# Two attention layers of a graph network: where the bias, the scaling and the normalisation are computed

## The chip, the cores and the metric

The kernel runs on one core of one Trainium2 chip. The metric is the device time of one execution in microseconds (us); the number quoted for a kernel is the median of several runs. A core has a matrix engine (TensorE, PE in the profile, its weight loads PEld), a vector engine (VectorE, DVE), an activation engine (ScalarE, ACT), a general engine that here mostly issues gathers (GpSimd, POOL) and a queue engine (SyncE, SP). Each works through its own list of instructions in order and waits on semaphores for the others.

## The reference, cut to what matters

The reference is a stack of four graph layers over 50,000 nodes with 128 features and 50,000 edges sorted by destination. Each layer ends in a residual sum and a layer norm. The change touches the first two:

```
# layer 1 (4 heads)
out = segment_sum(x_j * alpha) + conv_bias
out = relu(out)
out = proj(tanh(|out|) * out / |out|)          # one factor per row
x   = layernorm(x + out)
# layer 2 (1 head)
h   = x @ W
e   = leaky_relu(h@att_src [src] + h@att_dst [dst])
out = segment_sum(h[src] * softmax(e)) + bias
x   = layernorm(x + out)
```

In both layers every node also sends a message to itself, and the attention weights alpha of a node sum to one. So a bias added to every message of layer 2 comes out of the weighted sum as the same bias added once.

## The kernel before

In the names here "layer 1" is `phase_layer(g, 0, 4)` (in the code `first` is true) and "layer 2" is `phase_layer(g, 1, 1)` (`first` is false). Both are built by the same function.

The edges and nodes lie in 28 chunks (`ECHUNK`) of 128 partitions times 14 rows (`KC`, in the function `K`). One chunk is one unit, and the work on a unit is spread over four or five steps, so that in one step each engine works on several units at different stages. A lag says how many steps behind the first stage a stage runs: gathers at lag 0; scores, exponentials and the segmented running sum ("body") at lag 1; in layer 1 the activation of the aggregated rows ("middle") at lag 2; residual sum and statistics of the norm ("tail") at lag `LS`, 3 in layer 1 and 2 in layer 2; the product with the next layer's weights at lag `LO = LS + 1`. The order within a step is written by hand for each engine. The first steps are FILL, the last DRAIN.

ScalarE, layer 1, in a step: `raise_scores` (L1627, an exponential; VectorE needs it at once); `lift` (L1635 ReLU of 14 rows in one instruction, then 14 squares with a sum, L1640); two copies of transposed rows out of PSUM (L1696); `moved_half(u, 0)` (L1670, L1671: the first half of the product out of PSUM); `raise_merged` (L1631); `moved_half(u, 1)`, a store; the tanh (L1705), for which VectorE waits at L1933; `normalise` (L1657, 14 instructions, one per row, with a scale and a bias per partition) and its store.

ScalarE, layer 2: `raise_scores`, `ease` (L1647, 15 scaled copies); the copy of transposed rows (L1710); the ReLU on the product (L1713); `raise_merged`; the copy of the rows transposed back (L1721), a store; `normalise` (14 rows) and its store.

TensorE, layer 1: two half products of 7 matmuls each into the same PSUM tile `pm` (L1599; an fp32 matmul is two MATMUL records in the trace, so a half product is 14), the second after `moved_half(u, 0)` has emptied it; then 14 transposes of what `normalise` has written (L1620). Layer 2: the product (L1605, 4 matmuls of 448 columns, 8 records), 14 transposes back (L1610), then the 14 transposes of L1620.

VectorE holds everything else: the tail's residual sum in layer 1 is 14 `scalar_tensor_tensor` (L1787: row times activation factor `nf` plus residual); in layer 2 it is a bias sum over all 14 rows (L1789) and two times 14 instructions (L1792, L1797). `nf` itself comes from L1933 and L1934 late in the step before. L1809 or, in layer 2, L1815 is the first instruction behind the wait for ScalarE's exponentials (`raised`, `eased`). After each layer `phase_mend` repairs one row per partition with a short serial chain.

Of the kernel before, what the change touches and what calls it, by code (L numbers as in the profile page):

```python
# [58 lines left out]
LU = 4  # L59
# [103 lines left out]
class Program:  # L163


    def __init__(self, nc, ins, out, ctx):
# [38 lines left out]
        self.bias0 = self.sb("bias0", [P, D])  # L205
        self.bias1 = self.sb("bias1", [P, D])
        self.pbrow = self.sb("pbrow", [1, D])
        self.outb = self.sb("outb", [P, D])
# [68 lines left out]
def phase_weights(g):  # L277

    nc, ins = g.nc, g.ins
    with ExitStack() as ctx:  # L280
# [59 lines left out]
        with nc.Block() as block:  # L340
# [47 lines left out]
            def _(v):  # L388
# [12 lines left out]
                for n in range(2):  # L401
# [4 lines left out]
                    own.wait()  # L406
                own.mark(nc.vector.tensor_copy(g.bu1[:, 0:1], bu1[:, :]))
                own.mark(nc.vector.memset(g.bc[:, :], 0.0))
                own.wait()
# [987 lines left out]
def lth(i, u):  # L1397

    return i * LU + (u + 1)
# [22 lines left out]
def phase_layer(g, layer, heads):  # L1422
# [11 lines left out]
    LS = 3 if first else 2  # L1434
    LO = LS + 1
    table = g.own0 if first else g.t1
    owned = g.own0s if first else g.t1
# [3 lines left out]
    with ExitStack() as ctx:  # L1441
# [59 lines left out]
        rooted = g.sem(pre + "rooted")  # L1501
        eased = g.sem(pre + "eased")
        joined = g.sem(pre + "joined")
        tanhed = g.sem(pre + "tanhed")
# [17 lines left out]
        with nc.Block() as block:  # L1522
# [62 lines left out]
            @block.tensor  # L1585
            def _(pe):
                mm = nc.tensor.matmul
                for i, part in lunits(pe):
                    for t in lsteps(part, LO):
                        for u in step(part, t, LO):  # L1590
                            if first:
                                for a in range(2):
                                    n = i * (2 * LU) + 2 * u + a
                                    pe.wait_ge(copied, n + 3)

                                    pe.wait_ge(moved, n + 1)
                                    for q in range(H):
                                        o = pm[:, q // 3, (q % 3) * out_w:(q % 3 + 1) * out_w]
                                        last = mm(o, xt[a][:, q * P:(q + 1) * P], g.w1aug[:, :], start=True, stop=True)  # L1599
                                    last.then_inc(product, 1)  # L1600
                            else:
                                pe.wait_ge(copied, lth(i, u) + 1)
                                pe.wait_ge(biased, lth(i, u))
                                for a in range(4):
                                    last = mm(pm[:, a, 0:HALF], g.projw[:, :], xt[:, a * HALF:(a + 1) * HALF],  # L1605
                                              start=True, stop=True)
                                last.then_inc(product, 1)
                                pe.wait_ge(biased, lth(i, u) + 1)
                                for q in range(K):
                                    last = nc.tensor.transpose(tile_of(pt, q), flat3(hf)[:, q * P:(q + 1) * P], g.ident[:, :])  # L1610
                                last.then_inc(back, 1)
                        for u in step(part, t, LS):
                            pe.wait_ge(normed, lth(i, u))

                            if first:
                                pe.wait_ge(copied, i * (2 * LU) + 2 * u + 2)
                            else:
                                pe.wait_ge(moved, lth(i, u))
                            for q in range(K):
                                last = nc.tensor.transpose(tile_of(pt, q), xn[u % 2][:, q, :], g.ident[:, :])  # L1620
                            last.then_inc(turned, 1)

            @block.scalar
            def _(act):
# [25 lines left out]

                def normalise(u):
                    act.wait_ge(shifted, lth(i, u))
                    if not (part == FILL and u < 2):
                        act.wait_ge(xstored[u % 2], lfill(i, u - 2, 2) * 16)
                        act.wait_ge(turned, lth(i, u))
                    for k in range(K):
                        last = nc.scalar.activation(xn[u % 2][:, k, :], ob[u % NO][:, k, :], ACT.Identity,  # L1657
                                                    bias=sh[u % 2][:, k:k + 1],
                                                    scale=rt[(u + LS) % 2][:, 0, k:k + 1])
                    last.then_inc(normed, 1)  # L1660
                    act.wait_ge(normed, lth(i, u))
                    act.dma_start(state_rows(g.x[layer + 1], i * LU + u), xn[u % 2][:, :, :]).then_inc(xstored[u % 2], 16)
# [20 lines left out]
                for i, part in lunits(act):  # L1683
                    for t in lsteps(part, LO):
                        for u in step(part, t, 1):
                            raise_scores(u)
                            if not first:
                                ease(u)
                        if first:
                            for u in step(part, t, 2):  # L1690
# [15 lines left out]
                        else:  # L1706
# [10 lines left out]
                            for u in step(part, t, LO):  # L1717
                                act.wait_ge(back, lth(i, u))
                                if not (part == FILL and u < 2):
                                    act.wait_ge(tstored[u % 2], lfill(i, u - 2, 2) * 16)  # L1720
                                nc.scalar.copy(tr[u % 2][:, :, :].rearrange("p k d -> p (k d)"), flat3(pt)[:, 0:K * P]  # L1721
                                               ).then_inc(moved, 1)
                                store_rows(u, lth(i, u) + 1)
                        for u in step(part, t, LS):
                            normalise(u)
                for b in range(2):
# [4 lines left out]
            def _(v):  # L1731
# [21 lines left out]
                for i, part in lunits(v):  # L1753
                    for t in lsteps(part, LS):
# [25 lines left out]
                        for u in tail:  # L1780
# [4 lines left out]
                            if first:  # L1785
                                for k in range(K):
                                    own.mark(stt(o[:, k, :], o[:, k, :], nf[:, k:k + 1], xu[:, k, :], ALU.mult, ALU.add))  # L1787
                            else:
                                own.link(tt(xu[:, :, :], xu[:, :, :],  # L1789
                                            g.bias1[:, :].unsqueeze(1).to_broadcast([P, K, D]), ALU.add))  # L1790
                                for k in range(K):
# [139 lines left out]
                        for u in middle:  # L1931
                            v.wait_ge(tanhed, lth(i, u))
                            own.link(nc.vector.tensor_scalar(nt[:, :], nt[:, :], MAX_NORM, None, ALU.min))  # L1933
                            own.link(tt(nf[:, :], nt[:, :], root[:, 1, :], ALU.mult))  # L1934
                        if first:
# [12 lines left out]
def phase_mend(g, layer, heads):  # L1948
# [9 lines left out]
    with ExitStack() as ctx:  # L1958
# [42 lines left out]
        with nc.Block() as block:  # L2001
# [22 lines left out]
            def _(pe):  # L2024
                pe.wait_ge(normed, 1)
                nc.tensor.transpose(pt[:, 0:P], xn[:, :], g.ident[:, :]).then_inc(turned, 1)
                pe.wait_ge(copied, 1)
                last = nc.tensor.matmul(pm[:, 0:out_w], xt[:, :], g.w1aug[:, :] if first else g.projw[:, :],
                                        start=True, stop=first)
                if not first:  # L2030
# [22 lines left out]
            def _(v):  # L2053
# [40 lines left out]
                else:  # L2094
                    own.link(tt(x[:, :], x[:, :], se[:, 0:D], ALU.add))
                    own.link(tt(x[:, :], x[:, :], g.bias1[:, :], ALU.add))
                    own.link(tt(ob[:, :], ob[:, :], x[:, :], ALU.add))
# [1022 lines left out]
```

## Time and profile before

| | us |
|---|---|
| median of 3 runs | 6543.43 (6539.59 to 6543.6) |
| the profiled execution's own time | 6534.31 |
| its span, first to last instruction | 6532.6 |
| layer 1, 23 steady steps | 1172.99 to 1809.48 |
| layer 2, 24 steady steps | 2036.26 to 2610.21 |

The profiled execution is 9 us shorter than the median of the timed runs. The span is divided into phases one after another; the two layers take about a quarter of it, and the two phases of a recurrent network and a message phase behind them, which the diff does not touch, take most of the rest. Steady steps are counted from one group of transposes (L1620) to the next.

### The profile page before, as it was taken

To read this page: it belongs to the slowest core of one execution; us is meant where nothing else is said; L and a number is where in the kernel's file an instruction comes from. 1 tells how busy PE (TensorE), PEld (TensorE's weight loads), DVE (VectorE), ACT (ScalarE), POOL (GpSimd) and SP (SyncE) were. 2 spreads that over 40 slices of the span, in tenths; PEclk is the share of its full clock that TensorE was granted. 3 is DMA by queue.
4 is the path that set the end of the run, shared out by engine and by line. 5 is a ranking of instruction groups with operands and counts; after the bars stand their busy time and mean duration, and the time that the engine had idled before them with its cause. 6 is when DMAs were issued, how large, how long until landed. Compare 5 with 4: busy or idle time off the path is not lost. (4 is left out here: it accounts for less than half of the span.)

```text
span 6532.6 us, 64959 instructions
## 1 busy us (share of the span) xinstructions
PE 4369.1 (67%) x15481; PEld 2568.7 (39%) x15481; DVE 5100.4 (78%) x12778; ACT 2668.5 (41%) x5657; POOL 3531.1 (54%) x3057
## 2 busy tenths in 40 slices
PE   0123320333323444499999998999999996988886
PEld 0023310332322222255555554555555553544443
DVE  5768884999958999477777775899999994777775
ACT  2337751555535666222222222233333333444443
POOL 0007776777717665344444440666666644777776
PEclk9567765556565666699999999999999998999998
DMA  4227764767736776244444442444444434666663
GB/s 85 75 56 192 194 173 113 212 213 215 215 107 205 243 244 227 99 140 137 137 138 138 138 138 102 129 138 138 138 138 138 138 117 147 192 186 182 185 184 108
DMA packets 784850, 1011.16 MB, mean 155 GB/s; under 512 B 110593, under 2 KB 621252, under 8 KB 783130
## 3 DMA queue, kind: packets, MB, share of 16 engines
q1 hardware_dynamic: 552242, 567.62, 29.4%
q0 software_dynamic: 96208, 213.87, 11.5%
q10 hardware_dynamic: 136080, 226.42, 10.2%
q14 instruction: 243, 1.99, 0.1%
q8 instruction: 77, 1.26, 0.1%
HBM read 652.65 MB, written 354.98 MB: 154 GB/s over the span
## 5 line engine op out<-in xcount | busy, mean ns | idle before, releaser
L2469 PE MATMUL r_pm<-r_hm,r_w 128*128 128x448 f32 x3584 | 1369.1, 540 | 1.8 <-DVE r_at L2665 1.8
L2424 POOL DMA_INDIRECT r_r<-hr,r_idx x784 | 1017.4, 1298 | 305.1 <-issue 214.0
L2619 DVE SCALAR_TENSOR_TENSOR r_hm<-r_types,r_ht 128x896 f32<-128x896 f32 x896 | 1039.1, 1195 | 141.2 <-PE r_pm L2469 102.0
L2469 PEld LDWEIGHTS r_pm<-r_hm,r_w 128*128 128x128 f32 x3584 | 674.0, 191 | 629.2 <-issue 615.2
L1620 PE MATMUL y_pt<-ident,y_xn 128*128 128x128 f32 x784 | 181.7, 424 | 794.1 <-ACT y_xn L1657 794.1
L1154 POOL DMA_INDIRECT own0s<-q_r,place_i x392 | 393.9, 1005 | 550.7 <-DVEq L1380 439.6
L1566 POOL DMA_INDIRECT y_r<-own,y_idx x392 | 522.9, 1334 | 119.5 <-issue 119.5
L2820 POOL DMA_INDIRECT out<-f_xn,f_odx x392 | 411.8, 1050 | 127.5 <-issue 119.1
L1566 POOL DMA_INDIRECT y_r<-t,y_idx x392 | 412.8, 1053 | 119.4 <-issue 118.5
L1620 PEld LDWEIGHTS y_pt<-ident,y_xn 128*128 128x128 f32 x784 | 159.6, 226 | 807.6 <-ACT y_xn L1657 807.6
L2812 POOL DMA_INDIRECT f_r<-x,f_idx x392 | 391.3, 998 | 143.2 <-issue 118.2
L2420 POOL COPY r_idx<-from_ii 128x7 int32 (+1 forms) x112 | 50.0, 446 | 695.1 <-PE r_px L2461 523.4
L2446 PE MATMUL r_pa<-r_kept_at,wih 128*128 128x448 f32 x896 | 376.5, 543 | 8.9 <-ACT r_rg L2569 8.9
L2446 PE MATMUL r_pa<-r_h,whh 128*128 128x448 f32 x896 | 374.4, 540 | 0.0
L2435 POOL TENSOR_TENSOR r_rs<-r_ve,mhalf 128x7 f32<-128x7 f32 x56 | 125.6, 2242 | 410.6 <-DVE r_ve L2640 410.6
L1181 PE MATMUL q_pm<-w0aug,q_xt 128*128 128x138 f32 x784 | 146.7, 341 | 288.3 <-ACT q_xt L1191 288.3
L2555 ACT ACTIVATE r_hy<-r_h 128x896 f32<-128x896 f32 x112 | 106.5, 951 | 559.6 <-DVE r_h L2653 559.6
L1599 PE MATMUL y_pm<-w1aug,y_xt 128*128 128x130 f32 x784 | 167.1, 395 | 227.2 <-ACT y_xt L1696 194.7
L2625 DVE TENSOR_TENSOR r_rg<-r_rg,r_pb 128x896 f32<-128x896 f32 x112 | 121.8, 1087 | 247.3 <-PE r_pb L2446 247.3
L1657 ACT ACTIVATE y_xn<-y_ob,y_sh,y_rt 128x128 f32<-128x128 f32 x784 | 307.2, 479 | 15.5 <-ACT y_tr L1721 13.3
L2574 ACT ACTIVATE r_z<-r_pa,gb 128x896 f32<-128x896 f32 x112 | 112.8, 1007 | 396.0 <-PE r_pa L2446 396.0
L2569 ACT ACTIVATE r_rg<-r_pa,gb 128x896 f32<-128x896 f32 x112 | 112.8, 1007 | 388.8 <-PE r_pa L2446 388.3
(539 smaller groups left out, 10589.0 us busy)
## 6 DMA issues: line engine op xcount, KB each, us to landing
r_lines<-lin SPq DMA_DIRECT2D x112, 896.0 KB, 6.4
f_lines<-lin SPq DMA_DIRECT2D x56, 1344.0 KB
states<-y_r SPq DMA_DIRECT2D x56, 952.0 KB, 9.1
x<-y_xn ACTq DMA_DIRECT2D x56, 896.0 KB, 5.6
r_types<-lin SPq DMA_DIRECT2D x112, 448.0 KB, 4.0
y_se<-own0s SPq DMA_DIRECT2D x28, 959.0 KB, 7.4
own<-q_r SPq DMA_DIRECT2D x98, 266.0 KB, 5.2
t<-y_tr ACTq DMA_DIRECT2D x28, 924.0 KB, 4.0
```

Source lines behind the costliest of these rows:

```text
L1154: pool.indirect_dma_start(out=g.own0s, out_offset=bass.IndirectOffsetOnAxis(ap=g.place_i[:, b * S + q:b * S + q + 1], axis=0), in_=r[b % 2 ...
L1181: last = nc.tensor.matmul(pm[m % 2][:, q // 2, o:o + ROW0 + 1], xt[m % 2][:, q * P:(q + 1) * P], g.w0aug[:, :], start=True, stop=True)
L1566: pool.indirect_dma_start(out=r[u % 4][:, k + 1, 0:width], out_offset=None, in_=table, in_offset=bass.IndirectOffsetOnAxis(ap=idx[u % 4][: ...
L1599: last = mm(o, xt[a][:, q * P:(q + 1) * P], g.w1aug[:, :], start=True, stop=True)
L1620: last = nc.tensor.transpose(tile_of(pt, q), xn[u % 2][:, q, :], g.ident[:, :])
L1657: last = nc.scalar.activation(xn[u % 2][:, k, :], ob[u % NO][:, k, :], ACT.Identity, bias=sh[u % 2][:, k:k + 1], scale=rt[(u + LS) % 2][:, ...
L2424: pool.indirect_dma_start(out=r[u % 4][:, q, :], out_offset=None, in_=g.hr[n], in_offset=bass.IndirectOffsetOnAxis(ap=idx[u % 4][:, q:q + ...
L2446: last = mm(bank[:, a, 0:HALF], wt[:, k * D:(k + 1) * D], tile[:, a * HALF:(a + 1) * HALF], start=start, stop=stop)
L2469: last = mm(pm[:, a, 0:HALF], w[:, k, :], hm[:, k, a * HALF:(a + 1) * HALF], start=(k == 0), stop=(k == TYPES - 1))
L2619: nc.vector.scalar_tensor_tensor(hm[:, k, :], types[u % 2][:, 0, :], float(k), ht[u % 2][:, :], ALU.is_equal, ALU.mult).then_inc(masked, 1)
L2812: pool.indirect_dma_start(out=r[u % 4][:, q, :], out_offset=None, in_=g.x[3], in_offset=bass.IndirectOffsetOnAxis(ap=idx[u % 4][:, q:q + 1 ...
L2820: pool.indirect_dma_start(out=g.out, out_offset=bass.IndirectOffsetOnAxis(ap=odx[u % 4][:, q:q + 1], axis=0), in_=xn[u % 2][:, q, :], in_o ...
```

## The change

Layer 2: the sum with the bias (L1789, and one instruction in `phase_mend`) goes. In its place TensorE, in layer 1, adds the bias to the product that layer 2 reads: before each product matmul a matmul of a 128x128 tile of ones with `biasm` (the bias in row 0, zeros elsewhere). `normalise` of a unit is split: rows 0 to 7 at the end of the step as before, rows 8 to 13 and the store in the next step, behind `ease`; the transposes follow there, at the head of TensorE's step. Layer 1: ScalarE multiplies the 14 rows by `nf` (`scale_rows`, new, behind the tanh and ahead of `normalise`), and VectorE's residual sum becomes one plain sum over all rows.

```diff
+                own.link(nc.vector.memset(g.biasm[:, :], 0.0))
+                own.mark(nc.vector.tensor_copy(g.biasm[0:1, 0:D], g.bias1[0:1, :]))
...
+    SPLIT = 8
...
             def _(pe):
+                def turn_rows(u):
+                    pe.wait_ge(normed, lth(i, u))
+                    if first:
+                        pe.wait_ge(copied, i * (2 * LU) + 2 * u + 2)
+                    else:
+                        pe.wait_ge(moved, lth(i, u))
+                    for q in range(K):
+                        last = nc.tensor.transpose(tile_of(pt, q), xn[u % 2][:, q, :], g.ident[:, :])
+                    last.then_inc(turned, 1)
                 for i, part in lunits(pe):
                     for t in lsteps(part, LO):
+                        if not first:
+                            for u in step(part, t, LO):
+                                turn_rows(u)
                         for u in step(part, t, LO):
...
-                                        last = mm(o, xt[a][:, q * P:(q + 1) * P], g.w1aug[:, :], start=True, stop=True)
+                                        mm(o, g.ones[:, :], g.biasm[:, :], start=True, stop=False)
+                                        last = mm(o, xt[a][:, q * P:(q + 1) * P], g.w1aug[:, :], start=False, stop=True)
...
-                        for u in step(part, t, LS):
-                            (the waits and transposes of turn_rows)
+                        if first:
+                            for u in step(part, t, LS):
+                                turn_rows(u)

             def _(act):
+                def scale_rows(u):
+                    act.wait_ge(factor, lth(i, u))
+                    for k in range(K):
+                        last = nc.scalar.activation(ob[u % 4][:, k, :], ob[u % 4][:, k, :], ACT.Copy, scale=nf[:, k:k + 1])
+                    last.then_inc(scaled, 1)
+
-                def normalise(u):
+                def normalise(u, some):
...
-                    for k in range(K):
+                    for k in some:
...
+                def store_normed(u):
                     act.wait_ge(normed, lth(i, u))
                     act.dma_start(state_rows(g.x[layer + 1], i * LU + u), xn[u % 2][:, :, :]).then_inc(xstored[u % 2], 16)
...
                             raise_scores(u)
                             if not first:
                                 ease(u)
+                        if not first:
+                            for u in step(part, t, LO):
+                                normalise(u, range(SPLIT, K)).then_inc(normed, 1)
+                                store_normed(u)
...
+                        if first:
+                            for u in step(part, t, 2):
+                                scale_rows(u)
                         for u in step(part, t, LS):
-                            normalise(u)
+                            if first:
+                                normalise(u, range(K)).then_inc(normed, 1)
+                                store_normed(u)
+                            else:
+                                normalise(u, range(SPLIT))

             def _(v):
...
-                                for k in range(K):
-                                    own.mark(stt(o[:, k, :], o[:, k, :], nf[:, k:k + 1], xu[:, k, :], ALU.mult, ALU.add))
+                                v.wait_ge(scaled, lth(i, u))
+                                own.mark(tt(o[:, :, :], o[:, :, :], xu[:, :, :], ALU.add))
                             else:
-                                own.link(tt(xu[:, :, :], xu[:, :, :],
-                                            g.bias1[:, :].unsqueeze(1).to_broadcast([P, K, D]), ALU.add))
...
-                            own.link(tt(nf[:, :], nt[:, :], root[:, 1, :], ALU.mult))
+                            if not (part == FILL and u == 0):
+                                v.wait_ge(scaled, lth(i, u - 1))
+                            tt(nf[:, :], nt[:, :], root[:, 1, :], ALU.mult).then_inc(factor, 1)
```

`phase_mend` changes alike: one more matmul with the ones after layer 1, the bias sum gone after layer 2.

## Rows read from the trace of the kernel before

**Rows 1.** The page's first line.
```profile
span 6532.6 us, 64959 instructions
```

**Rows 2.** Busy time by engine in the steady steps of layers 1 and 2.
```profile
core 0: us, PE busy (x) PEld busy (x) DVE busy (x) ACT busy (x) POOL busy (x), PEclk, DMA share, GB/s
1172.99:1809.48 636.49, 214.05 (x966) 193.44 (x966) 604.79 (x2347) 353.54 (x1196) 454.24 (x340) 0.59 0.70 214
2036.26:2610.21 573.95, 261.56 (x864) 165.25 (x864) 525.79 (x2572) 367.00 (x816) 383.83 (x350) 0.64 0.69 238
```

**Rows 3.** Timeline, one step of layer 1: start us, us, engine, line.
```profile
1416.49 0.21 ACT L1705 ACTIVATE y_nt<-y_nm 128x14 f32<-128x14 f32 x1 [1.53 <-DVE y_nm L1918]
1416.62 5.48 ACT L1657 ACTIVATE y_xn<-y_ob,y_sh,y_rt 128x128 f32<-128x128 f32 x14
...
1418.92 0.17 DVE L1934 TENSOR_TENSOR y_nf<-y_nt,y_rt 128x14 f32<-128x14 f32 x1
...
1425.88 3.76 DVE L1787 SCALAR_TENSOR_TENSOR y_ob<-y_ob,y_nf,y_x 128x128 f32<-128x128 f32 x14
1426.00 0.26 ACT L1627 ACTIVATE y_e<-y_e 128x64 f32<-128x64 f32 x1 [3.90 <-DVE y_e L1777]
...
1429.86 0.17 DVE L1809 CAST y_origin<-y_r 128x14 int32<-128x14 f32 x1 [0.22 <-DVE y_ob L1787]
...
1432.91 3.40 PE L1599 MATMUL y_pm<-w1aug,y_xt 128*128 128x130 f32 x14 [7.51 <-ACT y_xt L1696]
```

**Rows 4.** Timeline of layer 1: half products and drain.
```profile
1492.96 1.80 PE L1599 MATMUL y_pm<-w1aug,y_xt 128*128 128x130 f32 x14 [1.16 <-ACT y_tr L1671]
...
1849.42 3.37 PE L1599 MATMUL y_pm<-w1aug,y_xt 128*128 128x130 f32 x14 [1.16 <-ACT y_tr L1671]
...
1854.67 0.17 DVE L1934 TENSOR_TENSOR y_nf<-y_nt,y_rt 128x14 f32<-128x14 f32 x1
```

**Rows 5.** Timeline, one step of layer 2.
```profile
2323.49 3.25 PE L1620 MATMUL y_pt<-ident,y_xn 128*128 128x128 f32 x14 [7.73 <-ACT y_xn L1657]
...
2328.51 1.63 ACT L1710 COPY y_xt<-y_pt 128x1792 f32<-128x1792 f32 x1
...
2330.19 5.88 PE L1605 MATMUL y_pm<-y_xt,projw 128*128 128x448 f32 x8 [3.44 <-ACT y_xt L1710]
...
2336.10 1.75 ACT L1713 ACTIVATE y_hf<-y_pm,projb 128x1792 f32<-128x1792 f32 x1 [5.96 <-PE y_pm L1605]
...
2338.79 0.17 DVE L1896 TENSOR_TENSOR y_den<-y_r,y_e 128x14 f32<-128x14 f32 x1
...
2341.73 2.02 DVE L1789 TENSOR_TENSOR y_x<-y_x,bias 128x1792 f32<-128x1792 f32 x1
2341.84 5.49 ACT L1657 ACTIVATE y_xn<-y_ob,y_sh,y_rt 128x128 f32<-128x128 f32 x14 [0.49 <-ACT y_tr L1721]
...
2347.75 0.21 ACT L1627 ACTIVATE y_e<-y_e 128x16 f32<-128x16 f32 x1 [0.42 <-ACT y_xn L1657]
2348.00 4.49 ACT L1647 ACTIVATE y_r<-y_r,y_e 128x128 f32<-128x128 f32 x15
2352.39 1.63 ACT L1710 COPY y_xt<-y_pt 128x1792 f32<-128x1792 f32 x1
2352.52 0.16 DVE L1815 TENSOR_TENSOR y_e<-y_e,y_dn 128x1 f32<-128x1 f32 x1 [1.05 <-ACT y_r L1647]
```

**Rows 6.** Timeline of TensorE, drain of layer 2.
```profile
2639.10 5.02 PE L1605 MATMUL y_pm<-y_xt,projw 128*128 128x448 f32 x8 [1.74 <-ACT y_xt L1710]
...
2660.43 6.29 PE L1605 MATMUL y_pm<-y_xt,projw 128*128 128x448 f32 x8 [1.74 <-ACT y_xt L1710]
```

**Rows 7.** Granted clock (PEclk, share of full speed) in three stretches.
```profile
2018.65:2024.85 6.20, 6.20 (x8) 2.52 (x8) 6.20 (x35) 0.00 (x0) 4.67 (x6) 0.50 0.21 53
2024.85:2031.68 6.83, 1.89 (x15) 1.51 (x14) 6.04 (x43) 4.60 (x6) 5.23 (x6) 1.00 0.68 201
1314.88:1318.29 3.41, 0.00 (x0) 0.00 (x0) 3.38 (x15) 3.08 (x11) 2.80 (x3) 1.00 1.08 266
```

More of the change, by code:

```diff
@@ L206, in __init__ @@
         self.bias1 = self.sb("bias1", [P, D])
+        self.biasm = self.sb("biasm", [P, D + 2])
         self.pbrow = self.sb("pbrow", [1, D])
@@ L1502, in phase_layer @@
         eased = g.sem(pre + "eased")
+        factor = g.sem(pre + "factor")
+        scaled = g.sem(pre + "scaled")
         joined = g.sem(pre + "joined")
@@ L1611, in _ @@
                                 last.then_inc(back, 1)
-                        for u in step(part, t, LS):
[L1613 to L1621, printed above, removed]
+                        if first:
+                            for u in step(part, t, LS):
+                                turn_rows(u)
             @block.scalar
@@ L1659, in normalise @@
                                                     scale=rt[(u + LS) % 2][:, 0, k:k + 1])
-                    last.then_inc(normed, 1)
+                    return last
+                def store_normed(u):
                     act.wait_ge(normed, lth(i, u))
@@ L2027, in _ @@
                 pe.wait_ge(copied, 1)
+                if first:
+                    nc.tensor.matmul(pm[:, 0:out_w], g.ones[:, :], g.biasm[:, :], start=True, stop=False)
                 last = nc.tensor.matmul(pm[:, 0:out_w], xt[:, :], g.w1aug[:, :] if first else g.projw[:, :],
-                                        start=True, stop=first)
+                                        start=not first, stop=first)
                 if not first:
@@ L2095, in _ @@
                     own.link(tt(x[:, :], x[:, :], se[:, 0:D], ALU.add))
-                    own.link(tt(x[:, :], x[:, :], g.bias1[:, :], ALU.add))
                     own.link(tt(ob[:, :], ob[:, :], x[:, :], ALU.add))
```

## The prediction

> **What bounds the kernel now.** I read the span first [rows 1], then the windows of the two layers [rows 2], then the timeline of one step of each [rows 3, 5]; the phases behind them are untouched and I leave them at their time. A step of layer 1 takes 636.49 / 23 = 27.67 us, one of layer 2 573.95 / 24 = 23.91 us. VectorE is busy 604.79 of 636.49 us (95%) in layer 1 and 525.79 of 573.95 (92%) in layer 2 [rows 2]. The share alone says "take work off VectorE", so the question is what comes last in each step when VectorE is faster.
>
> In layer 1 VectorE sets the step: ScalarE idles 3.90 us for VectorE's scores before L1627 and 1.53 us before its tanh [rows 3]; VectorE's own gap at L1809 is 0.22 us. In layer 2 it is the other way round: VectorE idles 1.05 us before L1815 because `ease` (L1647) ends late, and ScalarE does so because its whole step is one chain with TensorE: copy L1710, product, ReLU L1713 (ScalarE had idled 5.96 us for the product), transposes back, copy, 14 rows of `normalise`, exponential, `ease`, and L1710 again 23.88 us later [rows 5]. Only the transposes (3.25 us) lie beside that chain, under L1627 and `ease`. So layer 2 is bound by the chain ScalarE - TensorE, not by VectorE.
>
> **Layer 1, part by part.** VectorE: 14 instructions of L1787 in 3.76 us [rows 3] become one sum of 128x1792, the shape and operation of L1789, 2.02 us [rows 5]: -1.74 us a step, if VectorE still sets it.
>
> ScalarE: 14 scaled copies of one row each. L1647 is the same instruction, 15 in 4.49 us, 0.30 us each [rows 5]: +4.2 us a step. ScalarE has room for that in sum (353.54 / 23 = 15.4 us busy [rows 2]), but not where it stands. `scale_rows` waits for `nf`, which L1934 gives at 1419.09; `normalise` had started at 1416.62, 2.5 us earlier [rows 3], and is queued behind it, and behind that the exponential L1627 for which VectorE waits at L1809.
>
> (The Trainium skill, "ScalarE: Activation LUTs", section "Rules for kernel authors", says of plain multiplications and sums to use VectorE, not ScalarE. The rows agree as to cost, 4.2 us gained by ScalarE against 1.74 us saved; by that rule alone the transfer loses wherever ScalarE is last.)
>
> TensorE: each half product doubles from 14 to 28 records. Its granted clock is at one of two levels, 1.2 GHz (0.50) or 2.4 GHz (1.00) [rows 7]. A half takes 3.40 us at the lower [rows 3] and 1.80 at the upper [rows 4]; doubled, less one matmul's latency counted once, about 6.6 and 3.45 us. Call the new halves d0 and d1.
>
> Now ScalarE's step has no slack left; it is one loop, each length from rows:
> - L1627 at 1426.00 to the first half product at 1432.91: 6.91 us (ReLU, squares, copies between) [rows 3]
> - d0, then 1.16 us (copy of the half out of PSUM) and d1 [rows 4]
> - end of the second half (1849.42 + 3.37 = 1852.79) to the end of L1934 (1854.84): 2.05 us, the drain step in which VectorE already waits for the tanh [rows 4]
> - L1934 to `scale_rows` 0.05, 14 rows 4.20, then from the start of `normalise` to L1627 5.91 (2341.84 to 2347.75 [rows 5]): 10.16 us
>
> Sum 20.28 + d0 + d1. At the upper level throughout (3.45 twice) 27.2 us; then L1934 comes at its old place, 1419.09, which is 17.1 us after L1809 (1429.86 - 27.85 = 1402.01), and with 10.16 and 0.28 for L1627 the step is 27.5: no gain. At the lower level throughout (6.6 twice) 33.5. The clock rises in the midst of unbroken work: 6.20 us after its start in the first product of layer 2 [rows 7], and in the drain a product of the same size took 5.02 us against 6.29 [rows 6], so a rise some 3.5 us in. I take 4.5 us: d0 = 4.5 + 2.1 / 2 = 5.6; d1, right behind it, at the upper level, 3.5 (after a rise the level held for 6.83 us [rows 7]). The step becomes 29.4 us, +1.7. 25 steps have all stages: **+42 us**. VectorE's saving turns into a wait at L1809 and L1933.
>
> Drain: in the three last steps ScalarE is last already [rows 4]. One has `scale_rows` (+4.2) and two longer halves (+2.2), two have longer halves alone (+3.3 each): **+13 us**.
>
> **Layer 2, part by part.** VectorE: L1789 goes, -2.02 us [rows 5]. It is not on the chain; VectorE's wait of 1.05 us at L1815 grows to about 3. Price of the saving: 0.
>
> The split of `normalise` takes 6 rows (6 x 0.39 = 2.35 us) from ahead of L1627 to behind `ease`; ScalarE does the same 14 rows a step. But the transposes, which wait for the last row, no longer lie under L1627 and `ease`: L1710 now waits for them. The chain: `ease` 4.40, 6 rows 2.35, semaphore 0.05, transposes 3.25, copy to product 1.74 [rows 6], product d, 0.03, from L1713 to `normalise` 5.74 (2336.10 to 2341.84), 8 rows 3.1, L1627 0.25 [rows 5] = 20.9 + d. Before it was 18.0 + 5.88. With d unchanged the step would be 26.8 us, +2.9.
>
> What works against that is the clock: product and transposes are now 1.74 us apart instead of 3.44. After some of layer 1's 3.25 us transposes the clock stood at 2.4 GHz (the third row of [rows 7]). In the drain, where the gap is 1.74 already, the product took 5.02 and 6.29 us [rows 6]. All 8 records at the upper level would take about 3.2 (half of 6.29, rounded up for latency), so d lies between 3.2 and 6.3 and the step between 24.1 and 27.2. A step near 24 us nearly repeats the place of the rise in the block (the product took 5.88 in step after step before [rows 5]), so I expect runs of steps with d at 3.2 and now and then one at 5 to 6: mean 3.7, step 24.6, +0.7. Over 26 steps **+18 us**. A gain would need transposes at the upper level too (3.25 to 1.75, -1.3 us a step); but TensorE idles over 12 us before them (chain above), and they ran at the lower level in every steady step; I exclude it.
>
> The exponential L1631 now comes behind L1713, at 9.1 + d after `ease`; VectorE's L1896 waits for it. From L1896 to L1815 VectorE needs 13.73 - 1.05 - 2.02 = 10.66 us [rows 5], so it is ready at 20 + d: 1 us before the chain, close, still hidden.
>
> Two moved queues: ScalarE's store of `xn` is issued behind the 6 rows, under the transposes; gathers and SP queue only get more time, as the steps grow. `phase_mend` and the weights: two more matmul records and one vector instruction less, +1 us.
>
> **Sum.** 42 + 13 + 18 + 1 = +74 us: the profiled execution from 6534.3 to 6608. The median of the runs shown is 9 us above it, so I predict 6543.4 + 74 = **6617 us**.
>
> **Rivals.**
> 1. *VectorE sets both layers* (other side). If ScalarE's loop were shorter than VectorE's, layer 1 would win 1.74 x 25 = 43 us and layer 2, down to ScalarE's present pace, nothing or up to 2.02 x 26 = 52. For it: 95% and 92% busy. Against: the loops above. It decides if the new halves together take under 5.6 us (20.28 + 5.6 = 25.9), which even the upper level (6.9) does not give, or if `scale_rows` could run before L1934. Layer 1's part alone with layer 2 as forecast: 6543 - 43 + 18 = 6518; with both 6450. Chance 6%.
> 2. *Upper clock level everywhere.* Twice the work keeps TensorE at 2.4 GHz: layer 1 27.5 (-4 us in all), drain +6, layer 2 24.1 (+6): about 6552, within 0.2%. For it: second halves of 1.80 us; against: the first half begins behind idle TensorE. (The Trainium skill, "TensorE: Matmul & The Clock Gate", part 1, says the throttled state is the default and activity releases it, so more work can pay for itself; the rows agree that both levels occur.) Chance 8%.
> 3. *Layer 2's products stay slow*, as in the drain (mean of 5.02 and 6.29: 5.65): step 26.6, +2.7 x 26 = 70 instead of 18, 6669 us. Chance 16%.
> 4. *Both halves of layer 1 stay low* (33.5): +145 us, over 6700. Against: work of 6.6 us on end saw a rise in every case. Chance 2%.
>
> My own case has 68%. Its own range is 6585 to 6645 (d0 between 4.9 and 6.6, layer 2 between +0.2 and +1.5 a step). The range 6560 to 6665 takes in most of case 2's neighbourhood and the lower part of case 3. No change that can be told is 0.2%, 13 us; faster 0.06, same 0.06, slower 0.88.
>
> **What would show it.** Layer 1's L1809 some 29.4 us apart, with idle time at L1809 put down to L1627 and at L1933 to the tanh; `scale_rows` starting right behind L1934 and L1657 behind it; half products of about 5.6 and 3.5 us. Layer 2: ScalarE's L1710 waiting 3.3 us for L1620, product records at 2.4 GHz in most steps, L1815 idle about 1 us, steps at 24 to 25 with some near 26.5. A layer-1 step under 27 us, or a layer-2 step under 23.9, would refute the loops.

## The result, and the profile after

The changed kernel takes 6611.77 us (median of 4, 6611.35 to 6615.22) against 6541.51 (median of 4, 6539.02 to 6543.6): ratio 1.0108, 95% interval 1.0092 to 1.0124, or +70 us. The prediction was 6617, +74 us.

The profiled execution of the changed kernel took 6615.22 us and its span is 6613.5. Busy time of each engine in 23 steady steps of layer 1, which answers to [rows 2]:

```profile
core 0: us, PE busy (x) PEld busy (x) DVE busy (x) ACT busy (x) POOL busy (x), PEclk, DMA share, GB/s
1158.45:1825.83 667.38, 278.68 (x1610) 261.29 (x1610) 566.36 (x2047) 450.33 (x1518) 453.53 (x351) 0.70 0.65 203
```

A step of layer 1 takes 667.38 / 23 = 29.02 us instead of 27.67, and VectorE, 95% busy before, is 85% busy: 24.6 us a step instead of 26.3. The work left VectorE as meant, and the step grew all the same. One step of layer 1 on ScalarE (start us, us, engine, line), with the lines that answer to [rows 3]. In the changed kernel L1667 is `scale_rows`, L1676 `normalise`, L1640 `raise_scores` (the exponential for the scores), L1644 `raise_merged`, L1691 the copy of a half product out of PSUM and L1730 the tanh:

```profile
1403.43 0.81 ACT L1691 COPY y_tr<-y_pm 128x780 f32<-128x780 f32 x1 [5.34 <-PE y_pm L1619]
...
1404.30 0.31 ACT L1644 ACTIVATE y_e<-y_e 128x112 f32<-128x112 f32 x1
1407.96 0.81 ACT L1691 COPY y_tr<-y_pm 128x780 f32<-128x780 f32 x1 [3.35 <-PE y_pm L1619]
...
1409.34 0.21 ACT L1730 ACTIVATE y_nt<-y_nm 128x14 f32<-128x14 f32 x1 [0.40 <-ACT y_tr L1692]
1410.01 4.20 ACT L1667 ACTIVATE y_ob<-y_ob,y_nf 128x128 f32<-128x128 f32 x14 [0.45 <-DVE y_nf L1966]
1414.11 5.48 ACT L1676 ACTIVATE y_xn<-y_ob,y_sh,y_rt 128x128 f32<-128x128 f32 x14
...
1419.99 0.26 ACT L1640 ACTIVATE y_e<-y_e 128x64 f32<-128x64 f32 x1 [0.40 <-ACT y_xn L1676]
```

The same step on VectorE (L1819 is the residual sum, L1839 the first instruction behind the wait for `raise_scores`, L1963 the one behind the tanh, L1926 the one behind `raise_merged`):

```profile
1404.64 0.22 DVE L1926 TENSOR_TENSOR y_den<-y_r,y_e 128x56 f32<-128x56 f32 x1 [0.92 <-ACT y_e L1644]
...
1409.59 0.17 DVE L1963 TENSOR_SCALAR y_nt<-y_nt 128x14 f32<-128x14 f32 x1 [1.35 <-ACT y_nt L1730]
...
1416.62 2.02 DVE L1819 TENSOR_TENSOR y_ob<-y_ob,y_x 128x1792 f32<-128x1792 f32 x1
1420.28 0.18 DVE L1839 CAST y_origin<-y_r 128x14 int32<-128x14 f32 x1 [1.64 <-ACT y_e L1640]
```

ScalarE no longer waits for VectorE before L1640 (3.90 us in [rows 3]) but goes from one thing straight to the next, or waits for TensorE: 5.34 and 3.35 us for the two half products. VectorE now waits three times in this step: 0.92 us for L1644, stuck behind the first half (a wait that 12 of the 23 steps have); 1.35 us for the tanh, behind the second; 1.64 us at L1839 for the exponential behind `normalise`. The residual sum is one instruction of 2.02 us, as costed.

Layer 2: ScalarE, TensorE and VectorE in one of the quick steps, answering to [rows 5], and first of TensorE's lines a slow product from another step. L1735 is the copy of transposed rows, L1738 the ReLU on the product, L1660 `ease`, L1601 the transposes, L1625 the product, L1845 VectorE's first instruction behind the wait for `ease`:

```profile
2445.07 2.40 ACT L1676 ACTIVATE y_xn<-y_ob,y_sh,y_rt 128x128 f32<-128x128 f32 x6
...
2450.81 1.65 ACT L1735 COPY y_xt<-y_pt 128x1792 f32<-128x1792 f32 x1 [3.34 <-PE y_pt L1601]
2455.83 1.75 ACT L1738 ACTIVATE y_hf<-y_pm,projb 128x1792 f32<-128x1792 f32 x1 [3.37 <-PE y_pm L1625]
...
2461.57 3.19 ACT L1676 ACTIVATE y_xn<-y_ob,y_sh,y_rt 128x128 f32<-128x128 f32 x8 [0.49 <-ACT y_tr L1746]
2464.66 0.20 ACT L1640 ACTIVATE y_e<-y_e 128x16 f32<-128x16 f32 x1
2464.89 4.49 ACT L1660 ACTIVATE y_r<-y_r,y_e 128x128 f32<-128x128 f32 x15
2469.28 2.40 ACT L1676 ACTIVATE y_xn<-y_ob,y_sh,y_rt 128x128 f32<-128x128 f32 x6
```

```profile
2401.86 5.50 PE L1625 MATMUL y_pm<-y_xt,projw 128*128 128x448 f32 x8 [1.74 <-ACT y_xt L1735]
...
2447.53 3.25 PE L1601 MATMUL y_pt<-ident,y_xn 128*128 128x128 f32 x14 [12.36 <-ACT y_xn L1676]
2452.51 3.27 PE L1625 MATMUL y_pm<-y_xt,projw 128*128 128x448 f32 x8 [1.74 <-ACT y_xt L1735]
```

```profile
2445.20 0.16 DVE L1845 TENSOR_TENSOR y_e<-y_e,y_dn 128x1 f32<-128x1 f32 x1 [1.07 <-ACT y_r L1660]
```

ScalarE's copy L1735 waits 3.34 us for the transposes, which before lay under other work. The product takes 3.27 us in three steps of four and 5.50 in the fourth, instead of 5.88 in step after step. From one step to the next the lengths are 24.21, 24.22, 24.11 and 26.45 us in turn.

Where the time went, from ScalarE's first exponential of layer 1 on (profiled executions, us):

| stretch | before | after | difference |
|---|---|---|---|
| first to last exponential, layer 1 | 738.30 | 771.08 | +32.8 |
| from there to the first one of layer 2 (drain, repair) | 149.95 | 170.58 | +20.6 |
| first to last exponential, layer 2 | 647.35 | 661.51 | +14.2 |
| the rest behind it | 3922.0 | 3926.8 | +4.7 |

That is 72 us. The last row takes in layer 2's own drain and repair. Layer 1 itself begins 8.6 us later than in the trace of before (1083.57 against 1074.97), in phases of which the diff touches only the setup of `biasm`. The ten variants below have that setup too and begin layer 1 between 1077 and 1081 us. Against the changed kernel's 1083.6, code that is the same up to there differs by 6 us from one execution to another. So most of the 8.6 us can be scatter, which no run separates from the setup; with it the two profiled times differ by 81 us, and the medians by 70.

### The profile page after: what moved, and what is told of

The parts are those of the page before. It is cut to its first block and busy times, and to the rows that moved or that the text cites. A ratio compares the mean times of both kernels' runs of the same rounds, so it can differ in the third digit from the quotient of the medians.

```text
span 6613.5 us, 66566 instructions
## 1 busy us (share of the span) xinstructions
PE 4408.6 (67%) x16267; PEld 2642.8 (40%) x16267; DVE 4999.1 (76%) x12387; ACT 2784.3 (42%) x6049; POOL 3513.3 (53%) x3057
## 5 line engine op out<-in xcount | busy, mean ns | idle before, releaser
L1601 PE MATMUL y_pt<-ident,y_xn 128*128 128x128 f32 x784 | 181.1, 424 | 971.4 <-ACT y_xn L1676 971.4
L1572 POOL DMA_INDIRECT y_r<-own,y_idx x392 | 506.1, 1291 | 119.5 <-issue 119.5
L1601 PEld LDWEIGHTS y_pt<-ident,y_xn 128*128 128x128 f32 x784 | 159.5, 226 | 983.6 <-ACT y_xn L1676 983.6
L1676 ACT ACTIVATE y_xn<-y_ob,y_sh,y_rt 128x128 f32<-128x128 f32 x784 | 309.6, 479 | 15.5 <-ACT y_tr L1746 13.2
L1618 PE MATMUL y_pm<-biasm,ones 128*128 128x130 f32 x784 | 194.3, 337 | 138.8 <-ACT y_xt L1721 106.3
```

What stands on the lines that cost most here:

```text
L1572: pool.indirect_dma_start(out=r[u % 4][:, k + 1, 0:width], out_offset=None, in_=table, in_offset=bass.IndirectOffsetOnAxis(ap=idx[u % 4][: ...
L1618: mm(o, g.ones[:, :], g.biasm[:, :], start=True, stop=False)
```

## The experiments

The change has three edits: the scaled copies on ScalarE (S), the bias as a product in place of VectorE's sum (B), the split of `normalise` in layer 2 (P). The runs switch them one by one, in copies of the changed kernel; the diffs below are cut to what matters. Each time is compared with the kernel before on the same chip, whose median was 6536.61 us for e1, e2, e4 and e5, 6535.56 for e3, e6, e8 and e9, and 6538.38 for e7 and e10. "Step 1" and "step 2" are mean steady steps of the two layers (which steps are taken moves step 1 by less than 0.1 us), "drain" the second row of the table above. Line numbers of the variants differ from both kernels; the text names what a line is.

| run | edits | median us | ratio (95%) | step 1 | step 2 | drain |
|---|---|---|---|---|---|---|
| before | | | 1 | 27.67 | 23.9 | 150.0 |
| e1 | S | 6530.60 | 0.9991 (0.9982 to 1.0000) | 27.22 | 23.9 | 157.1 |
| e2 | B | 6542.19 | 1.0008 (0.9999 to 1.0017) | 27.65 | 23.9 | 162.3 |
| e3 | P | 6555.61 | 1.0030 (1.0019 to 1.0042) | 27.68 | 24.75 | 150.5 |
| e4 | S, B | 6585.14 | 1.0076 (1.0062 to 1.0090) | 29.01 | 23.9 | 168.5 |
| e5 | B, P | 6564.56 | 1.0047 (1.0033 to 1.0061) | 27.62 | 24.75 | 159.2 |
| after | S, B, P | 6611.77 | 1.0108 (1.0092 to 1.0124) | 29.01 | 24.75 | 170.6 |
| e6 | S, copies late | 6518.81 | 0.9974 (0.9963 to 0.9985) | 26.86 | 23.9 | 155.7 |
| e7 | S late, B, P | 6589.01 | 1.0073 (1.0056 to 1.0089) | 28.46 | 24.75 | 167.7 |
| e8 | B, `normalise` in the wait | 6469.71 | 0.9898 (0.9881 to 0.9914) | 27.61 | 21.04 | 161.0 |
| e9 | S late, `normalise` in the wait | 6501.30 | 0.9945 (0.9928 to 0.9962) | 26.87 | 23.05 | 158.8 |
| e10 | S, B, P at row 13 | 6607.05 | 1.0104 (1.0088 to 1.0121) | 29.02 | 24.75 | 168.4 |

**e1, scaling alone.** Against the kernel before:

```diff
+                        if first: for u in step(part, t, 2): scale_rows(u)     # ahead of normalise
-                                    own.mark(stt(o[:, k, :], o[:, k, :], nf[:, k:k + 1], xu[:, k, :], ALU.mult, ALU.add))
+                                v.wait_ge(scaled, lth(i, u)); own.mark(tt(o, o, xu, ALU.add))
```

> Layer 1's part on ScalarE alone (14 scaled copies there, one plain sum on VectorE); bias sum and normalisation as before. Theory (ScalarE's loop, 20.28 us plus the two half products, and never below 27.5 because the scaled copies wait for the factor): the halves stay at 3.4 and 1.8 to 3.4 us, so a step of layer 1 takes 27.5 us against 27.67, the three drain steps about 4 us more, layer 2 unchanged at 23.9: no change, 6541 us, ratio 1.000. Rival (VectorE sets the step): 1.74 us a step less, 25.9 us, -43 us, ratio 0.993. Rival (the copies on ScalarE cost by themselves, whatever the product): +1 us a step or more, ratio 1.004 or above.

Measured: -6 us, with an interval that touches 1; step 1 27.22. Of 1.74 us taken off VectorE 0.45 arrive. Waits over 23 steps of layer 1 (engine, line, waited for: us in total, times, longest), of `scale_rows` for the factor and of VectorE for `raise_scores`:

```profile
ACT y_ob L1674 <- DVE y_nf L1989: 37.8, 23, 2.4
DVE y_origin L1861 <- ACT y_e L1647: 35.6, 22, 1.6
```

ScalarE waits 1.6 us a step for the factor, and VectorE then 1.6 us for the exponential: the rest of the saving has gone into that wait. The rivals of -43 us and of +1 us a step fall. The step also came out under the 27.5 us that I had called its floor. That floor used 17.1 us for VectorE's way from L1809 to L1934, read from one step; in 14 steps of the kernel before it takes 16.7 to 17.1, 16.9 in the mean, which puts the floor at 27.3.

**e2, bias as a product alone.** Against the kernel before:

```diff
+                                        mm(o, g.ones[:, :], g.biasm[:, :], start=True, stop=False)
-                                own.link(tt(xu, xu, g.bias1 (broadcast), ALU.add))     # layer 2
```

> The bias as a product alone: doubled half products in layer 1, no bias sum in layer 2; scaling on VectorE and normalisation as before. Theory: in layer 1 ScalarE still idles for VectorE, the halves of 5 to 6 and 3.4 us end before the factor is due, so the step stays 27.7 us and only the drain grows (about 9 us); in layer 2 the 2.02 us saved on VectorE turn into idle time at the wait for ease, step 23.9. About 6550 us, ratio 1.001. Rival (VectorE sets layer 2): up to -1 to -2 us a step, -28 to -50 us, ratio 0.993 to 0.997. Rival (the product is on the path by itself): +1.5 us a step, ratio 1.007.

Measured: +6 us, with an interval that reaches 1; step 1 and step 2 unchanged, the drain 12 us longer. Layer 2, VectorE's wait for `ease` over 23 steps, first the kernel before, then e2:

```profile
DVE y_e L1815 <- ACT y_r L1647: 23.1, 23, 1.2
```

```profile
DVE y_e L1867 <- ACT y_r L1667: 70.7, 23, 3.5
```

(70.7 - 23.1) / 23 = 2.07 us more waiting a step: the bias sum of 2.02 us has become idle time. VectorE did not set layer 2.

**e4, scaling and bias product.** The changed kernel without the split:

```diff
-                        if not first: normalise(u, range(SPLIT, K)) ... ; turn_rows(u) at LO
+                            normalise(u, range(K)); turn_rows(u) at LS, as before
```

> The changed kernel with the split of the normalisation undone (scaling on ScalarE and bias as a product stay). Theory: layer 1 as in the changed kernel, steps of 28.46 and 29.56 us in turn (mean 29.0), drain about 15 to 20 us longer than before; layer 2 back at 23.9. About 6594 us, ratio 1.008: the two edits, each free alone, cost together 1.35 us a step. Rival (the split, not layer 1, makes most of the loss): ratio 1.003 or below. Rival (effects add up): the sum of the two single runs.

Measured: +49 us. The two edits cost -6 and +6 us singly; together they cost 49. The steps alternate between 28.46 and 29.56 us as in the changed kernel, and there ScalarE's wait for the factor, 1.6 us a step in e1, is down to 0.45. This is the signature of a loop with slack: each edit uses up slack, and only the second finds none.

**e5, bias product and split.** The changed kernel with the scaling back on VectorE (the reverse of the diff of e1).

> The changed kernel with the scaling back on VectorE (bias as a product and split stay). Theory: layer 1 back at 27.7 us a step (drain some 9 us longer), layer 2 as in the changed kernel, three steps of 24.2 and one of 26.4 in turn, mean 24.75, +0.85 a step, about +20 us. About 6568 us, ratio 1.004. Rival (layer 2 is what costs): ratio 1.009 or more. Rival (the split is free because the clock pays for the transposes): ratio 1.001.

Measured: +28 us, step 1 27.62, step 2 24.75. So of the 70 us of the change 28 hang on B and P and the other 42 on adding S to them. P simply adds up: 20 us alone (e3), 22 beside B (e5 against e2), 22 beside S and B (the change against e4). S and B do not add up.

**e3, split alone.** The kernel before with the split, the transposes at the head of TensorE's step; the bias sum stays.

```diff
-                            normalise(u)
+                            normalise(u, range(SPLIT))          # rows 8 to 13 behind ease, one step later
```

> The split of the normalisation alone; VectorE's bias sum stays in layer 2, layer 1 as before. Theory: the chain of layer 2 is 20.9 + d after the end of ease, but VectorE, whose exponential comes late, is ready only at 20.0 + 2.0 + d = 22.0 + d, so now VectorE ends last and the 2.02 us of the bias sum are on the path: steps of about 25.2 us with some longer, 1 us more than in the changed kernel; about +45 us, ratio 1.007. Rival (the chain with TensorE alone sets the step): as with the bias product, 24.75 us, +20 us, ratio 1.003.

Measured: +20 us, step 2 24.75: the rival was right and I was not. I had reckoned that VectorE, ready about 1 us after `ease`, would end last and lengthen the step. It is late by that much: in most steps it comes to this point 1.13 us after `ease` has ended, and does not wait. But before L1948 (the instruction behind `raise_merged`) it is idle again, in two steps of e3

```profile
2401.54 0.18 DVE L1948 TENSOR_TENSOR y_den<-y_r,y_e 128x14 f32<-128x14 f32 x1 [3.36 <-ACT y_e L1651]
...
2425.75 0.18 DVE L1948 TENSOR_TENSOR y_den<-y_r,y_e 128x14 f32<-128x14 f32 x1 [1.13 <-ACT y_e L1651]
```

Over the steady steps this idle time is 0.6 to 3.5 us. Being late at one wait cost nothing, since VectorE was early again at the next, and ScalarE waited for nothing of VectorE's in the whole of layer 2's steady steps. Whether an engine is on the loop is decided over a whole step, not at one semaphore.

**e10, the split at row 13.**

```diff
-    SPLIT = 8
+    SPLIT = 13
```

> The changed kernel with the split of normalise at row 13, so that one row instead of six stands behind ease. Theory: the chain of layer 2 holds all 14 rows, the transposes and the product wherever the split is, so the steps stay at 24.2 and 26.4 us, mean 24.75; within 3 us of the changed kernel, ratio to the kernel before 1.011. Rival (the cost of the split is the rows that delay the copy behind ease): five sixths of it go, 24.0 us a step, -18 us, ratio 1.008.

Measured: ratio 1.0104, step 2 24.75 as with row 8. How many rows are split off does not matter. What both splits have, and the kernel before had not, is ScalarE's wait of 3.3 us for the transposes.

**e6 and e7, the scaled copies behind `normalise`.** e6 is e1 and e7 the changed kernel with

```diff
-                        scale_rows(u)
                         normalise(u); store_normed(u)
+                        scale_rows(u)
```

> As the run with the scaling alone, but ScalarE's 14 scaled copies stand behind normalise instead of ahead of it. Theory: normalise no longer waits for the factor, ScalarE's loop is 6.9 + 3.4 + 1.2 + 1.8 to 3.4 + 1.5 + 5.9 + 4.2 = 25 to 26.5 us, and VectorE at 25.9 waits up to 0.8 us for the scaled rows: 26.3 to 26.8 us a step against 27.67, -25 to -30 us, drain +4; about -22 us, ratio 0.9965. Rival (it is ScalarE's added 4.2 us that matter, not their place): as the run with the scaling alone, -6 us, ratio 0.999.

> The changed kernel with ScalarE's scaled copies behind normalise in layer 1. Theory: with the doubled half products ScalarE's work and waits are one closed loop, 6.9 + 5.5 + 1.2 + 3.4 + 1.5 + 5.9 + 4.2 = 28.6 to 28.8 us, and the place of the copies saves only the wait for the factor (0.3 us a step): some 8 us less than the changed kernel, ratio to the kernel before 1.0095. Rival (the place alone was the fault, as the run without the bias product might suggest): layer 1 at 26.9 us a step, -53 us, ratio 1.003.

Measured: e6 -17 us (step 26.86, expected 26.3 to 26.8), e7 +51 us instead of +70 (step 28.46, expected 28.6 to 28.8). Without the bias product the place of the copies is worth 0.36 us a step against e1. In e7 it is about 0.55 us a step (19 us in the medians) where I had said 0.3 (8 us). In the changed kernel 0.67 us pass from the tanh to the copies (1409.34 to 1410.01), in which VectorE makes the factor; in e7 `normalise` follows the tanh after 0.12:

```profile
1426.15 0.21 ACT L1737 ACTIVATE y_nt<-y_nm 128x14 f32<-128x14 f32 x1 [0.40 <-ACT y_tr L1699]
1426.27 5.49 ACT L1683 ACTIVATE y_xn<-y_ob,y_sh,y_rt 128x128 f32<-128x128 f32 x14
```

The step stays far above 26.9, the value of the rival, so with B present it is the length of the loop that counts.

**e8 and e9, a version that beats both.** ScalarE idles 5.96 us a step in layer 2 while TensorE makes the product [rows 5]. Here all 14 rows of `normalise` move there, one step later, and the product and what follows one step later too. e8 has the bias product and VectorE's scaling, e9 the bias sum and the late copies of e6.

```diff
-    LO = LS + 1
+    LN = LS + 1 if not first else LS
+    LO = LN + 1
...
                                 nc.scalar.copy(xt[:, :], flat3(pt)[:, 0:K * P]).then_inc(copied, 1)
+                            for u in step(part, t, LN):
+                                normalise(u, range(K)).then_inc(normed, 1)
+                                store_normed(u)
+                            for u in step(part, t, LO):
                                 act.wait_ge(product, lth(i, u) + 1)
...
-                            normalise(u)                        # layer 2, at the end of ScalarE's step
...
-                            for u in step(part, t, LS): turn_rows(u)
+                            for u in step(part, t, LN): turn_rows(u)
```

> A version meant to beat both. Layer 1 with the bias as a product, scaling on VectorE; layer 2 without the bias sum, and all 14 rows of normalise moved one step later, to where ScalarE waits 5.96 us for the product (product one step later too). Theory: the chain ScalarE - TensorE of layer 2 falls from 23.9 by 5.9 to 18.0 us, VectorE's 20.8 us or GpSimd's 15 gathers (some 21 us) set the step: 21.2 us, 26 times -2.7 = -70 us; one more step of fill or drain +19, drain of layer 1 +6: -45 us, ratio 0.993. Rival (moving the rows only moves the wait, VectorE or gathers were as close as the chain): ratio 0.998 to 1.003.

> The same move of normalise in layer 2, but with VectorE's bias sum kept, and layer 1 with the scaled copies behind normalise and no bias product. Theory: layer 1 26.6 us a step (-25 us), layer 2 set by VectorE at 22.9 us (-26 us), one more step +19, drain +4: -28 us, ratio 0.9957; the 2.02 us of the bias sum now do count in layer 2, so it is slower there than the run with the bias product by about 1.7 us a step. Rival: no dependence of layer 2 on the bias sum (same step as in that run).

Measured: e8 -66 us, ratio 0.9898, step 2 21.04; e9 -34 us, step 2 23.05. Both moved further than expected: the additional step of the pipeline cost less than the 19 us that I had set for it. It falls into the stretch behind layer 2's last exponential, and that is 2.8 us longer in e8 and 3.9 in e9 than in the trace of before. Layer 2 of e8, ScalarE in one step (`normalise`, the ReLU on the product, `raise_merged`), and what GpSimd waits for in 24 steps:

```profile
2300.31 5.50 ACT L1683 ACTIVATE y_xn<-y_ob,y_sh,y_rt 128x128 f32<-128x128 f32 x14
...
2306.76 1.75 ACT L1750 ACTIVATE y_hf<-y_pm,projb 128x1792 f32<-128x1792 f32 x1 [0.96 <-PE y_pm L1632]
2311.32 0.23 ACT L1651 ACTIVATE y_e<-y_e 128x28 f32<-128x28 f32 x1 [2.80 <-DVE y_e L1940]
```

```profile
POOL y_r L1578 <- issue: 100.9, 331, 0.3
...
POOL y_tl L1591 <- issue: 7.3, 24, 0.3
```

`normalise` fills the wait (0.96 us of it left), ScalarE now waits 2.80 us for VectorE, and GpSimd waits for nothing but its own 0.3 us between gathers, 15 a step. VectorE waits for no other engine either, so both are at the bound in e8, and this run does not tell which of the two would give way first. And the bias sum, worth nothing in e2, is worth 2.0 us a step between e9 and e8: in both ScalarE waits for VectorE, and in e9 VectorE has 2.02 us more to do.

## Why the prediction came out as it did

- *Layer 1's loop, 20.28 + d0 + d1.* Right in mechanism and nearly in size. Halves of 4.96 and 6.05 us in turn (mean 5.5; said 5.6) and 3.37 (said 3.5) give 29.15; measured 29.01, said 29.4. The halves come in two sizes, of which the one figure taken is nearly the mean. The factor in the loop, the copies behind it, VectorE's waits at L1839 and L1963 are in the trace as written. What VectorE saved went into those waits.
- *25 steps, +42 us.* Mis-sized: +32.8. The term was 1.7 us a step and measured 1.34, because the three small overestimates (d0, d1, and 0.14 in the constant) add up.
- *Drain, +13 us.* Mis-sized the other way: +20.6. Singly, S adds 7.2 us there, where 4.2 had been priced, and B 12.4 (9.2 to 12.4 in the three runs with B and without S), where 2.2 + 3.3 + 3.3 = 8.8 had been. The price of B took halves of 3.4 us before; in the last two units before three of the four took 1.80 or 1.83, and doubling these cost more: the six halves of the last three units take 27.1 us in e2 against 15.6. What S costs beyond its 4.2 us of copies was not followed up. From the kernel before:

```profile
1868.67 1.80 PE L1599 MATMUL y_pm<-w1aug,y_xt 128*128 128x130 f32 x14 [1.16 <-ACT y_tr L1671]
...
1881.76 1.83 PE L1599 MATMUL y_pm<-w1aug,y_xt 128*128 128x130 f32 x14 [0.99 <-ACT y_xt L1696]
1884.75 1.80 PE L1599 MATMUL y_pm<-w1aug,y_xt 128*128 128x130 f32 x14 [1.16 <-ACT y_tr L1671]
```

- *Layer 2's bias sum, price of the saving 0.* Shown by e2: step unchanged and 2.07 us more idle.
- *Layer 2's chain, 20.9 + d.* With d 3.27 it gives 24.2, with 5.50 26.4; measured 24.2 and 26.45. The mean of 24.6 was said, 24.75 came; +18 us said, +14.2 measured from first to last exponential. The 24 steady intervals are 17.5 us longer together; the first three of the layer came 3.3 us shorter than before (70.1 against 73.4), which the sum did not have. The pattern of some quick steps and then a slow one was as described. e10 shows that the number of rows split off does not make the cost; the wait of 3.3 us for the transposes is in the trace.
- *VectorE 1 us ahead of the chain in layer 2.* In the changed kernel it waits 1.07 us for `ease`, so this holds. What I drew from it for e3, that 2 us more would put VectorE on the path, was wrong: it also has idle time at the instruction behind `raise_merged` (L1926 in the changed kernel).
- *The rivals.* VectorE as the bound of both layers: e1 and e2 refute it, though 95% and 92% busy spoke for it. (The Trainium skill, "Perfetto Trace Analysis", section "Identifying the Most-Contended Engine", says to find the bottleneck by occupancy and to optimise the engine with the highest first. In layer 2 the measurement goes the other way: VectorE is 92% busy, 2.02 us off it gain nothing, and ScalarE at 64% and TensorE at 46% carry the step.) The upper clock level everywhere did not occur: each first half began at the lower level. The slow products of the drain came in one step of four.

The sum of 74 us was 3.7 us above the measured 70.3. That it came so near is partly luck: layer 1's steps were 9 us too dear and layer 2 4, the drain 8 too cheap and the rest 4, and these misses nearly cancel.

What stays open: the 4.7 us behind layer 2's last exponential and the later start of layer 1. The changed kernel, e7 and e10 have the same edits from there on but for the place of the split, and take 3926.8, 3926.7 and 3921.9 us, so the 4.7 us is no more than such kernels differ by.

## What to carry to other kernels

Before work is taken off the busiest engine, write down every loop that closes over one step (each engine in its own order, with what it waits for) and compare their lengths; the busy share does not tell which is longest, and an engine that is 92% busy can still be waiting. Ask of a moved instruction what it waits for and what is queued behind it: 4.2 us on a half idle ScalarE were free until the waits ahead of them grew, and two edits that cost nothing singly cost 49 us together. The cheap place for work on an in-order engine is inside a wait that it has anyway, even if it means one more stage of lag: that gave 66 us where the change lost 70.

## What the runs showed of the hardware

TensorE's clock level made the loss smaller than its work would have. A first half product of 28 records took 4.96 or 6.05 us and not the 6.6 that it would take at the lower level throughout (an estimate from 3.40 us for 14 records [rows 3]), the second, which followed 1.16 us later, 3.37, wholly at the upper level:

```profile
1403.86:1409.00 5.14, 3.36 (x28) 3.20 (x28) 3.57 (x11) 1.73 (x5) 4.23 (x4) 1.00 0.27 56
```

In layer 2 a product 1.74 us behind the transposes took 3.27 us in three steps of four, where one 3.44 us behind them had taken 5.88 [rows 5]. The gap alone does not decide it: behind the same 1.74 us it took 5.50 in the fourth step, and up to 6.29 in the drain of before [rows 6]. And step lengths settle into patterns: 23.89 us step after step in layer 2 of the kernel before, of e1, e2, e4 and e6; 28.46 and 29.56 in turn in layer 1 with S and B, or 27.9, 29.2 and 28.3 where the copies stand late (e7); three steps of 24.1 to 24.2 and one of 26.45 wherever the split is. With few exceptions these repeat to 0.1 us in separate kernels, so a mean step time can hide two or three kinds of step. In the changed kernel they differ in where in the block TensorE's clock rises: the two halves are 1.09 us apart and the two steps 1.10, the two products 2.23 and the two steps 2.24.
